# Attention and routed feed-forward on eight cores: another order in the start, in the routing stage and in the tail

## The chip, the cores and the metric

The kernel runs on one Trainium2 chip, on 8 cores at once. Four batches of 512 tokens are split over the cores: two cores share a batch, and each computes 256 output rows, but works with all 512 tokens as keys. The cores do not exchange data. The metric is the device time in microseconds, that of the slowest core; a lower time is better.

## The reference

For x of shape (4, 512, 128):

```python
xn = layernorm(x)
out = x + attention(xn) + ffn(xn)

# attention: 16 heads of 8 columns, with a bias by relative distance
q, k, v = split(xn @ w_qkv.T)
scores = q @ k.T * 8 ** -0.5 + rel_bias_table[bucket(key - query)]
attention = softmax(scores) @ v @ w_proj.T + b_proj

# ffn: normalizes again, then four routed networks q, k, v and f
def fff(t, tree):                  # depth 8: 255 nodes, 256 leaves of width 16
    node = 0
    for _ in range(8):
        node = 2 * node + 1 + (t @ nw[node] + nb[node] > 0)
    leaf = node - 255
    return act(t @ w1[leaf] + b1[leaf]) @ w2[leaf] + b2[leaf]
q, k, v = fff(z, "q"), fff(z, "k"), fff(z, "v")        # relu
y = z + softmax(q @ k.T / sqrt(128)) @ v
ffn = y + fff(y, "f")                                  # gelu
```

The bias depends on the distance alone and is constant beyond 91 positions on either side. Each token has leaf weights of its own: 16 x 128 values of w1 and 16 x 128 of w2, in each of the four trees.

## The kernel before

**Tiles.** A tile is 128 tokens, one to a partition. Trees q and f have 2 tiles on a core, k and v have 4: 12 tiles. For each tile two gathers by GpSimd (`fetch_in`, `fetch_out`) bring a row of w1 (2064 values) and one of w2 (2176 values) per token, some 1.06 and 1.11 MB, in four buffers each (`g1`, `g2`). A leaf unit is one of the 16 hidden columns: VectorE multiplies a 128 x 128 piece of w1 by the tokens and sums (`leaf_in`, L353). ScalarE applies the relu (`rectify`, L555) or gelu. The rows of w2 are multiplied by the hidden values, 10 of 16 by GpSimd (`products`, L218) and 6 by ScalarE (`scale`, L550), and TensorE sums the 16 pieces and b2 with identity matmuls (`fold_first` L793, `fold_rest` L804, in the tail `last_fold` L901).

**Start.** SyncE loads x, the one-hot matrix of the distance buckets, the table, constants and far biases. ScalarE loads the nodes, their biases, the paths and the weights. TensorE makes the bias line from the table (L642), ScalarE copies it (L469), SyncE writes it to DRAM and reads it back skewed into `strip` (L186), 16 heads x 310 columns per partition; GpSimd fills the other 330 columns of each head, which are constant (L227). VectorE and ScalarE normalize.

**Routing.** For a tree, TensorE multiplies the tokens by all nodes (`logits`, L655), VectorE turns the logits into bits (`decide`, L321), TensorE follows the paths (`follow`, L664), ScalarE marks the leaf (`leaves`, L491), TensorE reads its number (`numbers`, L676) and VectorE writes the index (`numbers`, L327). Keys and queries of the attention are made between these steps (`keys`, `queries`) and split into two parts, the high one by ScalarE, the rest by VectorE (`keys_rest` L332, `queries_rest` L338).

**Loop.** There are 32 units of one head and 128 queries. A unit has a score matmul (`scores`, L730) and a row maximum with the bias on VectorE (`row_max`, L384); ten of them (`LEAD`) run ahead of slot 0. A slot t has `scores(t + 10)`, the transposed scores (`scores_t`, L753, with strip L757 or L760), an exponential on ScalarE, and its share of leaf units, folds, values (L774) and output transposes. The tables `READY`, `FOLD_FIRST`, `FOLD_REST` and `SCORES2_AT` follow from `LEAF_SLOTS`. After slot `ROUTE_AT - 1` y is computed, tree f is routed and its gathers begin; the slots that are left follow. In the tail come the f leaves, the last products, the last folds and the projection (L914).

Each engine works its instructions off in the order in which its function issues them; what stands behind a waiting instruction waits too.

## Time and profile before

| | us |
|---|---|
| runs | 185.66, 185.83, 187.86 |
| median | 185.83 |
| profiled execution | 187.85 |
| its spans, cores 0 to 7 | 182.5, 180.6, 179.2, 182.4, 186.0, 181.3, 186.0, 181.5 |
| busy on core 4: PE, DVE, ACT, POOL | 152.0, 99.9, 69.4, 68.4 |

The page and all rows below are of core 4. PE is TensorE's matmuls, PEld its weight loads, DVE VectorE, ACT ScalarE, POOL GpSimd, SP SyncE. Times count from the span's start. L is a line of the kernel before. A matmul of 32-bit data appears as two records, so that counts in the trace are twice those of the program.

### The profile page before, as it was taken

How to read it: one execution, taken by the hardware profiler on the slowest of the kernel's cores; microseconds unless marked ns; L12 is line 12 of the kernel's file. 1: busy time of each engine (PE TensorE's matmuls, PEld its weight loads, DVE VectorE, ACT ScalarE, POOL GpSimd, SP SyncE). 2: the span in 40 equal slices, each digit the busy share in tenths (PEclk: the TensorE clock that was granted, in tenths of full speed). 3: DMA queues.
4: the chain of work that ended last, by engine and by line, in shares of the span. 5: the costliest groups of instructions: out<-in, count | busy, mean ns of one | idle time of the engine just before them, and what ended most of it. 6: DMA issues, size and time to landing. Idle time of an engine off the chain costs nothing.

```text
span 186.0 us, 2725 instructions; the slowest of 8 cores (179.2 to 186.0 us)
## 1 busy us (share of the span) xinstructions
PE 152.0 (82%) x910; PEld 109.5 (59%) x910; DVE 99.9 (54%) x528; ACT 69.4 (37%) x194; POOL 68.4 (37%) x57
## 2 busy tenths in 40 slices
PE   4098997999999699988799979498799969830895
PEld 0025553455679496967677758276697836510894
DVE  0167466866996559667739448564500043299110
ACT  3037554102364326436125523624741013734500
POOL 3004998750067217747063414013040006105400
PEclk9999999655557999999999999859999999995599
DMA  5817780799999992999845942000000002996000
GB/s 92 230 40 134 169 286 0 248 279 307 308 324 354 326 340 90 280 304 332 286 201 178 285 133 116 0 5 0 2 0 4 0 0 50 309 292 283 4 0 28
DMA packets 7918, 30.77 MB, mean 165 GB/s; under 512 B 944, under 2 KB 4448, under 8 KB 4832
## 3 DMA queue, kind: packets, MB, share of 16 engines
q0 software_dynamic: 3456, 26.05, 43.2%
q1 hardware_dynamic: 3296, 3.17, 6.8%
q10 hardware_dynamic: 1152, 1.38, 3.1%
q8 instruction: 7, 0.11, 0.3%
q14 instruction: 7, 0.06, 0.1%
HBM read 30.44 MB, written 0.16 MB: 164 GB/s over the span
## 4 chain that ended last, share of the span: by engine, by line
PE 67%; DVE 13%; ACT 8%; DMA 8%; issue 3%; SPq 0%; DVEq 0%
PE ps L804 12%; PE ps L793 11%; PE ps L757 8%; PE ps L730 6%; DVE g L353 6%; PE ps L901 5%; DMA tab_s<-in_table 4%; DMA g<-in_w1b,idx 4%; PE ps L760 3%; PE ps L774 3%; PE ps L753 3%; PE ps L655 2%; ACT g L550 2%; DVE ps L384 2%; PE ps L738 2%
## 5 line engine op out<-in xcount | busy, mean ns | idle before, releaser
L218 POOL TENSOR_TENSOR g<-g,act_h 128x640 f32<-128x640 f32 x24 | 29.8, 1261 | 66.2 <-ACT act_h L555 53.1
L353 DVE CUSTOM_DVE_ANT_0 g<-g,ps 128x128 f32<-128x128 f32 x160 | 44.8, 344 | 0.0
L384 DVE CUSTOM_DVE_ANT_0 ps<-ps,strip 128x512 f32<-128x512 f32 x32 | 22.3, 700 | 27.2 <-PE ps L730 27.0
L550 ACT ACTIVATE g<-g,act_h 128x128 f32<-128x128 f32 x72 | 22.2, 392 | 2.9 <-DMA g<-in_w2b,idx 2.8
L757 PE MATMUL ps<-strip,cst 128*128 128x256 f32 x64 | 20.9, 455 | 0.0
L730 PE MATMUL ps<-ks,qs 32*128 32x512 f32 x32 | 19.7, 624 | 0.6 <-DVE maxes L384 0.6
L539 ACT ACTIVATE pt<-ps 128x512 f32<-128x512 f32 x16 | 9.5, 597 | 27.4 <-PE ps L757 27.4
L200 POOL DMA_INDIRECT g<-in_w1b,idx x12 | 11.8, 983 | 19.6 <-DVE idx L327 17.3
L227 POOL TENSOR_SCALAR strip<-far_s 128x592 f32<-128x592 f32 (+1 forms) x2 | 13.8, 6887 | 14.2 <-DVE warm L311 14.2
L753 PE MATMUL ps<-qa,ks 32*128 32x256 f32 x64 | 18.0, 364 | 0.7 <-ACT pt L543 0.4
L353 DVE DVE_READ_ACCUMULATOR2_ANT hid<- 128x1 f32 x192 | 15.9, 83 | 0.0
L793 PE MATMUL ps<-cst,g 128*128 128x128 f32 x84 | 12.5, 307 | 2.8 <-ACT kT L564 2.1
L757 PEld LDWEIGHTS ps<-strip,cst 128*128 128x128 f32 x64 | 12.3, 214 | 3.7 <-issue 0.7
L804 PE MATMUL ps<-cst,g 128*128 128x128 f32 x120 | 14.5, 276 | 0.0
L804 PEld LDWEIGHTS ps<-cst,g 128*128 128x128 f32 x120 | 14.0, 192 | 0.5 <-issue 0.4
L200 POOL DMA_INDIRECT g<-in_w2b,idx x12 | 11.3, 944 | 8.2 <-PE ps L804 5.7
L793 PEld LDWEIGHTS ps<-cst,g 128*128 128x128 f32 x84 | 11.2, 214 | 4.8 <-ACT kT L564 3.0
L730 PEld LDWEIGHTS ps<-ks,qs 32*128 32x128 f32 x32 | 7.2, 226 | 10.7 <-DVE maxes L384 4.8
L353 DVE CUSTOM_DVE_ANT_0 g<-g,y 128x128 f32<-128x128 f32 x32 | 10.8, 410 | 4.3 <-DMA g<-in_w1b,idx 4.3
L753 PEld LDWEIGHTS ps<-qa,ks 32*128 32x128 f32 x64 | 10.8, 210 | 3.4 <-issue 1.4
L542 ACT ACTIVATE pt<-ps 128x128 f32<-128x128 f32 x16 | 4.4, 277 | 22.1 <-PE ps L760 22.1
L793 PE MATMUL ps<-g,cst 128*128 128x128 f32 x56 | 8.6, 315 | 2.1 <-ACT kT L564 1.1
(133 smaller groups left out, 211.4 us busy)
## 6 DMA issues: line engine op xcount, KB each, us to landing
strip<-bias_t SPq DMA_DIRECT2D x1, 2480.0 KB, 15.2
nodes<-in_nw ACTq DMA_DIRECT2D x1, 512.0 KB, 6.4
acc<-in_x SPq DMA_DIRECT2D x1, 256.0 KB, 7.7
wk_s<-in_wk ACTq DMA_DIRECT2D x1, 256.0 KB, 7.4
wq_s<-in_wq ACTq DMA_DIRECT2D x1, 256.0 KB, 8.0
g<-in_w1b,idx POOLq DMA_INDIRECT x12, 10.0
g<-in_w2b,idx POOLq DMA_INDIRECT x12, 11.5
cst<-in_cf SPq DMA_DIRECT2D x1, 130.0 KB, 7.3
```

Source lines behind the costliest of these rows:

```text
L200: pool.indirect_dma_start(out=buf[n % bufs][:], out_offset=None, in_=src[:, :], in_offset=bass.IndirectOffsetOnAxis(ap=idx[:, n:n + 1], ax ...
L218: G.tensor_tensor(w, w, act_h[:, n, first:first + count].unsqueeze(2).to_broadcast([P, count, P]), ALU.mult).then_inc(S["mul2"], 1)
L227: G.tensor_scalar(strip[:, :, first:end], far_s[:, k, :].unsqueeze(2).to_broadcast([P, H, end - first]), -1.0, None, ALU.mult).then_inc(S[ ...
L353: last = V.tensor_tensor_reduce(out=w[:, k, :], in0=w[:, k, :], in1=tokens, scale=1.0, scalar=g1[slot][:, LW * P + k:LW * P + k + 1], op0= ...
L384: V.tensor_tensor_reduce(out=b_, in0=b_, in1=strip[:, h, P * qt:P * qt + NS], scale=1.0, scalar=HIGHEST, op0=ALU.add, op1=ALU.min, accum_o ...
L539: A.activation(p[:, 0:NS], bank(ST_B[0]), ACT.Exp, scale=-1.0).then_inc(S["ex"], 1)
L550: last = A.activation(w, w, ACT.Copy, scale=act_h[:, n, k:k + 1])
L730: T.matmul(bank(SB_[u % 2]), qs[HR * j:HR * j + HR, g, qt * P:(qt + 1) * P], ks[HR * j:HR * j + HR, g, :], start=True, stop=True).then_inc ...
L753: T.matmul(ps[:, b_, i * NQ:(i + 1) * NQ], ks[HR * j:HR * j + HR, g, k * P:(k + 1) * P], qa[HR * j:HR * j + HR, g % 2, :], start=i == 0, s ...
L757: last = T.matmul(ps[:, b_, i * NQ:(i + 1) * NQ], ident, strip[:, head, i * P:i * P + NQ], start=False, stop=i == 1)
L793: T.matmul(quarter(FB, 0), *((w, ident) if t in "kq" else (ident, w)), start=k == LW, stop=False)
L804: last = T.matmul(quarter(FB, 0), *((w, ident) if t in "kq" else (ident, w)), start=False, stop=k == POOLED - 1)
```

## The change

- ScalarE issues its loads (nodes, their biases, paths, key and query weights) only when x has arrived.
- The far fill of `strip` goes from GpSimd (two instructions) to VectorE (five: four of 4 heads x 293 columns, one of 16 heads x 37), around `numbers("q")`. GpSimd's first instructions after its memsets are the gathers.
- The copy of xn2 into its accumulator bank goes ahead of the q bits. The banks of accumulator memory are reassigned, so that keys and queries have banks of their own in part, and some waits go.
- Seven of the ten first scores and row maxima stand between the steps of the k and v routings, with 12 leaf units of tile 0 (`BEFORE`). VectorE waits for strip (`d_u`) ahead of `row_max(0)`, which now comes ahead of `decide("k")`.
- `LEAF_SLOTS` is 22 instead of 24, and with it `ROUTE_AT` 24 instead of 26.
- In the tail GpSimd does 5 of a tile's 16 products, VectorE 5 (its multiplier copied into accumulator memory first), ScalarE 6. Half of the last tile's leaf units come behind the last normalization. ScalarE copies `attT` ahead of `scale`, and TensorE projects ahead of the last folds, with filler matmuls on `idle` between.

```diff
-LEAF_SLOTS = 24
+LEAF_SLOTS = 22
+BEFORE = 12
@@ leaf_units
-    n = EARLY_TILES * LW
-    return [divmod(c, LW) for c in range(s * n // LEAF_SLOTS, (s + 1) * n // LEAF_SLOTS)] if s < LEAF_SLOTS else []
+    n = EARLY_TILES * LW - BEFORE
+    return [divmod(BEFORE + c, LW) for c in range(s * n // LEAF_SLOTS, (s + 1) * n // LEAF_SLOTS)] if s < LEAF_SLOTS else []
@@ banks
-        LOGIT = {"q": (0, 1), "k": (5, 6), "v": (5, 6), "f": (7, 5)}
-        PATH = {"q": (3, 4), "k": (2, 4), "v": (2, 4), "f": (7, 5)}
-        ID_B = {"q": 7, "k": 7, "v": 7, "f": 6}
-        KB, QB, VB = (1, 3), 0, 6
+        LOGIT = {"q": (0, 1), "k": (5, 6), "v": (5, 6), "f": (5, 7)}
+        PATH = {"q": (3, 4), "k": (5, 6), "v": (5, 6), "f": (5, 7)}
+        ID_B = {"q": 2, "k": 2, "v": 2, "f": 6}
+        KB, QB, VB = (3, 3, 4, 4), (4, 3), 3
@@ gpsimd
-            pool.wait_ge(S["d_far"], 16)
-            pool.wait_ge(S["masks"], 1)
-            for k, first, end in ((0, 0, NEAR), (1, NEAR_END, SPAN)):
-                G.tensor_scalar(strip[:, :, first:end], far_s[:, k, :].unsqueeze(2).to_broadcast([P, H, end - first]),
-                                -1.0, None, ALU.mult).then_inc(S["filled"], 1)
...
                 products(n, 0, POOLED // 2)
-                products(n, POOLED // 2, POOLED - POOLED // 2)
@@ vector
+            dve.wait_ge(S["d_n"], 32)
+            dve.wait_ge(S["d_far"], 16)
+            decide("q")
+            for heads in (0, 4):
+                fill(1, NEAR_END, SPAN, heads, 4)
+            numbers("q")
+            for heads in (8, 12):
+                fill(1, NEAR_END, SPAN, heads, 4)
+            fill(0, 0, NEAR, 0, H)
+            keys_rest(0)
+            queries_rest(0)
             dve.wait_ge(S["zeroed"], 2)
             dve.wait_ge(S["d_u"], 16)
-            for u in range(LEAD):
+            row_max(0)
+            decide("k")
+            keys_rest(1)
+            row_max(1)
+            row_max(2)
+            keys_rest(2)
+            row_max(3)
+            numbers("k")
+            queries_rest(1)
+            decide("v")
+            row_max(4)
+            leaf_in(0, 0, 4, quarter(XB, 0))
+            keys_rest(3)
+            row_max(5)
+            leaf_in(0, 4, 4, quarter(XB, 0))
+            row_max(6)
+            leaf_in(0, 8, 4, quarter(XB, 0))
+            numbers("v")
+            for u in range(7, LEAD):
                 row_max(u)
...
+            def products(i):
+
+                n = EARLY_TILES + i
+                dve.wait_ge(S["g_act"], i + 1)
+                then(V.tensor_copy(ps[:, HB, i * LW:(i + 1) * LW], act_h[:, n, :]))
+                dve.wait_ge(G2[n % BUFS2], 16 * (n // BUFS2 + 1))
+                first, count_ = POOLED // 2, POOLED - POOLED // 2
+                w = units(g2[n % BUFS2], first, count_)
+                V.tensor_tensor(w, w, ps[:, HB, i * LW + first:i * LW + first + count_].unsqueeze(2).to_broadcast([P, count_, P]),
+                                ALU.mult).then_inc(S["mul1"], 1)
...
-            leaf_in(EARLY_TILES + 1, 0, LW, y[:, 1, :])
+            leaf_in(EARLY_TILES + 1, 0, LW // 2, y[:, 1, :])
             for t in range(HALF_HEADS, HALF_HEADS + PER_GROUP):
                 slot(t)
+            leaf_in(EARLY_TILES + 1, LW // 2, LW // 2, y[:, 1, :])
+            products(0)
+            products(1)
@@ scalar
+            act.wait_ge(S["d_x"], 16)
             act.dma_start(nodes[:], nw).then_inc(S["d_n"], 16)
@@ tensor
+            keep_busy(PRB, 4)
+            pe.wait_ge(S["attT_sb"], 1)
+            for q in range(QT):
+                last = T.matmul(quarter(PRB, q), attT[:, q * P:(q + 1) * P], wp_s[:], start=True, stop=True)
+            last.then_inc(S["proj"], 1)
             for i in range(QT):
-                pe.wait_ge(S["mul2"], products_before(EARLY_TILES + i) - 1)
+                keep_busy(SB_[0], 4)
+                pe.wait_ge(S["mul2"], 2 * EARLY_TILES + i + 1)
                 last_fold(i, [LW] + list(range(POOLED // 2)))
-                pe.wait_ge(S["mul2"], products_before(EARLY_TILES + i))
+                pe.wait_ge(S["mul1"], i + 1)
                 last_fold(i, range(POOLED // 2, POOLED))
```

**GpSimd, the start, before.** The two rows of L227 are the fill; g_0 and g_1 are the buffers of the q tiles.

```order
8 L223 MEMSET v 128x672
9 L227 ISA
10 L227 TENSOR_SCALAR strip<-far_s 128x16x37
11 L227 TENSOR_SCALAR strip<-far_s 128x16x293
12 L200 DMA g_0<-in_w1b,idx 128x2064
13 L200 DMA g_0<-in_w2b,idx 128x2176
```

**VectorE, the routing, of the change.** L318 is `decide`, L310 the fill, L324 `numbers`, L329 and L335 the remainders of keys and queries, L364 `row_max`, L307 the copy of xn2.

```order
28 L307 COPY ps<-xn 128x512
29 L318 TENSOR_SCALAR bits<-ps,nbs 128x256 x2
30 L310 TENSOR_SCALAR strip<-far_s 128x4x293 x2
31 L324 TENSOR_SCALAR idx<-ps 128x2
32 L310 TENSOR_SCALAR strip<-far_s 128x4x293 x2
33 L310 TENSOR_SCALAR strip<-far_s 128x16x37
34 L329 SCALAR_TENSOR_TENSOR ks<-ks,mk,ps 128x512
35 L335 SCALAR_TENSOR_TENSOR qs<-qs,cst,ps 128x512
36 L364 ISA ps,maxes<-ps,strip 128x512
```

The fill stands around the q numbers, and the first row maximum stands ahead of the k bits.

**TensorE, from the k logits to the values, before.** L655 is `logits`, L683 `keys`, L689 `queries`, L664 `follow`, L676 `numbers`, L730 `scores`, L856 the attention's v.

```order
13 L655 MATMUL ps<-xn2T,nodes 128x512 x2
14 L683 MATMUL ps<-xnT,wk_s 128x512
15 L689 MATMUL ps<-xnTr,wq_s 128x256 x2
16 L664 MATMUL ps<-bits,cbt 128x512 x4
17 L655 MATMUL ps<-xn2T,nodes 128x512 x2
18 L676 MATMUL ps<-cbt,leafT 128x1 x8
19 L683 MATMUL ps<-xnT,wk_s 128x512
20 L664 MATMUL ps<-bits,cbt 128x512 x4
21 L730 MATMUL ps<-ks,qs 128x512
22 L676 MATMUL ps<-cbt,leafT 128x1 x8
23 L730 MATMUL ps<-ks,qs 128x512
24 L856 MATMUL ps<-wv_s,xnT 128x128 x4
```

The same stretch of the change, with L704 `keys`, L708 `queries`, L678 `logits`, L687 `follow`, L699 `numbers` and L740 `scores`:

```order
14 L740 MATMUL ps<-ks,qs 128x512 x2
15 L687 MATMUL ps<-bits,cbt 128x512 x4
16 L740 MATMUL ps<-ks,qs 128x512
17 L704 MATMUL ps<-xnT,wk_s 128x512
18 L740 MATMUL ps<-ks,qs 128x512
19 L699 MATMUL ps<-cbt,leafT 128x1 x8
20 L708 MATMUL ps<-xnTr,wq_s 128x256 x2
21 L678 MATMUL ps<-xn2T,nodes 128x512 x2
22 L740 MATMUL ps<-ks,qs 128x512
23 L704 MATMUL ps<-xnT,wk_s 128x512
24 L740 MATMUL ps<-ks,qs 128x512
25 L687 MATMUL ps<-bits,cbt 128x512 x4
```

From the third score on, each waits for a row maximum, and the k paths, the v logits and the later keys stand behind scores.

## Rows read from the trace of the kernel before

**Rows 1.** Busy time by stretch: us, busy and instructions by engine, clock, DMA share, GB/s.

```profile
16.00:32.00 16.00, 14.23 (x70) 7.75 (x69) 9.40 (x19) 8.26 (x15) 15.01 (x4) 1.00 0.63 165
32.00:43.00 11.00, 10.09 (x26) 5.28 (x25) 8.04 (x23) 1.39 (x6) 6.48 (x7) 0.60 0.86 254
43.00:58.00 15.00, 15.00 (x48) 10.56 (x48) 11.84 (x77) 5.44 (x15) 5.21 (x5) 0.50 1.00 320
58.00:80.00 22.00, 20.57 (x164) 16.93 (x165) 15.41 (x94) 10.68 (x34) 10.89 (x11) 1.00 0.83 271
...
162.00:173.00 11.00, 2.62 (x35) 1.39 (x36) 10.66 (x64) 4.05 (x11) 2.56 (x2) 0.74 0.75 258
```

**Rows 2.** Timeline of VectorE and ScalarE, start: start us, us, instruction, [idle before].

```profile
8.49 0.87 DVE L265 BATCH_NORM_STATS2 bns<-acc 128x6 f32<-128x128 f32 x4 [8.49 <-DMA acc<-in_x]
...
11.26 0.19 ACT L471 ACTIVATE st<-st 128x8 f32<-128x8 f32 x1
```

**Rows 3.** Timeline of GpSimd: the fill and the first gather.

```profile
16.50 13.75 POOL L227 TENSOR_SCALAR strip<-far_s 128x592 f32<-128x592 f32 x2 [14.18 <-DVE warm L311]
30.43 1.15 POOL L200 DMA_INDIRECT g<-in_w1b,idx  x1 [0.18 <-issue]
```

**Rows 4.** DMA issues: what, queue, KB, us from issue to landing.

```profile
strip<-bias_t SPq DMA_DIRECT2D x1, 2480.0 KB, 15.2
...
bpb<-in_bp ACTq DMA_DIRECT2D x1, 64.0 KB, 10.0
...
bias_t<-pt SPq DMA_DIRECT2D x1, 27.3 KB, 1.8
```

**Rows 5.** Timeline of SyncE's and ScalarE's queues: when two transfers are issued.

```profile
13.18 0.38 SPq L186 DMA_DIRECT2D strip<-bias_t  x1
...
13.87 0.48 ACTq L481 DMA_DIRECT2D bpb<-in_bp  x1
```

**Rows 6.** Timeline of VectorE, routing and first row maxima; the last is slot 0's.

```profile
19.25 0.16 DVE L327 TENSOR_SCALAR idx<-ps 128x2 int32<-128x2 f32 x1 [1.82 <-PE ps L676]
...
23.35 1.40 DVE L321 TENSOR_SCALAR bits<-ps,nbs 128x512 bf16<-128x512 f32 x2
...
32.69 0.70 DVE L384 CUSTOM_DVE_ANT_0 ps<-ps,strip 128x512 f32<-128x512 f32 x1 [0.48 <-PE ps L730]
...
42.72 0.69 DVE L384 CUSTOM_DVE_ANT_0 ps<-ps,strip 128x512 f32<-128x512 f32 x1
```

**Rows 7.** Chain that ended last: the first fold; pieces of slots 24 and 25.

```profile
54.00 3.21 PE ps L793 x14
...
136.12 0.43 PE ps L753 x2
136.55 1.06 PE ps L757 x4
...
140.27 0.42 PE ps L760 x2
140.69 1.86 PE ps L774 x32
```

**Rows 8.** The same chain: the f gather, and leaf units of tile 9.

```profile
154.22 7.26 DMA g<-in_w1b,idx
...
168.97 0.27 DVE g L353
169.25 1.26 DVE g L353
```

**Rows 9.** Timeline of GpSimd and TensorE in the tail.

```profile
169.06 2.56 POOL L218 TENSOR_TENSOR g<-g,act_h 128x640 f32<-128x640 f32 x2 [10.12 <-DMA g<-in_w2b,idx]
...
164.59 0.44 PE L781 MATMUL ps<-cst,og 128*128 128x128 f32 x2 [0.51 <-ACT og L603]
172.75 1.22 PE L895 MATMUL ps<-cst,att 128*128 128x128 f32 x4 [7.72 <-DVE att L392]
...
179.80 3.96 PE L901 MATMUL ps<-g,cst 128*128 128x128 f32 x34
```

More of the change, by code:

```diff
@@ L314, in _, with fill @@
             V.tensor_copy(xn2T[:, NQ:NS], quarter(OTHER_B, 0, KT - QT)).then_inc(S["xn2T_sb"], 1)
+            dve.wait_ge(S["xn2T_sb"], 2)
+            dve.wait_ge(S["ln_xn2"], KT)
+            V.tensor_copy(bank(XB), xn2[:].rearrange("p t c -> p (t c)"))
+            def fill(k, first, end, heads, n):
+                V.tensor_scalar(strip[:, heads:heads + n, first:end],
+                                far_s[:, k, heads:heads + n].unsqueeze(2).to_broadcast([P, n, end - first]), -1.0, None, ALU.mult)
             def decide(t):
@@ L338, in queries_rest @@
                 V.scalar_tensor_tensor(both, both.bitcast(F32), cst[:, C_LQ:C_LQ + 1],
-                                       bank(QB).rearrange("p (g q) -> p g q", q=NQ), ALU.mult, ALU.add
+                                       bank(QB[pair]).rearrange("p (g q) -> p g q", q=NQ), ALU.mult, ALU.add
                                        ).then_inc(S["q_split"], 1)
@@ L357, in leaf_in @@
                     last.then_inc(S["red"], 1)
-            dve.wait_ge(S["d_n"], 32)
-            decide("q")
-            numbers("q")
-            keys_rest(0)
-            queries_rest(0)
-            keys_rest(1)
-            decide("k")
-            keys_rest(2)
-            queries_rest(1)
-            numbers("k")
-            decide("v")
-            keys_rest(3)
-            dve.wait_ge(S["bit"], 5)
-            V.tensor_copy(bank(XB), xn2[:].rearrange("p t c -> p (t c)"))
-            numbers("v")
             def row_max(u):
@@ L509, in _ @@
             keys_high(1)
+            leaves("k")
             keys_high(2)
             queries_high(1)
-            leaves("k")
             keys_high(3)
@@ L714, in _ @@
             queries(0)
-            keys(1)
-            logits("k", xn2T)
-            keys(2)
-            queries(1)
-            follow("k")
-            logits("v", xn2T)
-            numbers("k")
-            keys(3)
-            follow("v")
             def scores(u):
@@ L845, in slot @@
                     fold_first(FOLD_FIRST[t])
-            pe.wait_ge(S["k_split"], NG)
+            logits("k", xn2T)
+            pe.wait_ge(S["k_split"], 1)
+            keys(1)
+            pe.wait_ge(S["q_split"], 1)
+            scores(0)
+            scores(1)
+            follow("k")
+            scores(2)
+            keys(2)
+            scores(3)
+            numbers("k")
+            pe.wait_ge(S["k_split"], 2)
+            queries(1)
+            logits("v", xn2T)
+            scores(4)
+            pe.wait_ge(S["k_split"], 3)
+            keys(3)
+            scores(5)
+            follow("v")
+            scores(6)
+            numbers("v")
             pe.wait_ge(S["q_split"], 2)
-            scores(0)
-            numbers("v")
-            scores(1)
             pe.wait_ge(S["d_w"], 16 * 3)
-            pe.wait_ge(S["bit"], 6)
             for i in range(KT):
@@ L857, in _ @@
             last.then_inc(S["v_ps"], 1)
-            for u in range(2, LEAD):
+            for u in range(7, LEAD):
                 scores(u)
-            pe.wait_ge(S["leaf"], 6)
+            pe.wait_ge(S["k_split"], NG)
             max_rows(0)
             pe.wait_ge(S["v_sb"], 1)
+            pe.wait_ge(S["idx_sb"], 3)
             for t in range(ROUTE_AT):
@@ L910, in _ @@
                 last_fold(i, range(POOLED, LW)).then_inc(S["f_fold"], 1)
-                if i == 0:
-                    pe.wait_ge(S["attT_sb"], 1)
-                    for q in range(QT):
-                        last = T.matmul(quarter(PRB, q), attT[:, q * P:(q + 1) * P], wp_s[:], start=True, stop=True)
-                    last.then_inc(S["proj"], 1)
 def bucket_of(distance):
```

34 lines of the change are left out of this document (13 added, 21 removed).

## The prediction

> **What bounds the kernel now.** I read the page first, then the stretches, then the start, the loop and the tail instruction by instruction, all on core 4, one of the two cores that end last. The page gives TensorE 67% of the chain, but in stages with different limits. While the tokens are routed (16 to 32 us) TensorE is busy for 14.23 us of 16 at the full clock, 2.4 GHz. From 32 to 43 us it works in turns with VectorE and the granted clock falls (mean 0.60). From 43 to 58 us it has no pause and runs at 1.2 GHz (0.50) [rows 1]: at the full level these 15.0 us would be 7.5. The loop after it is TensorE's. Then come the last routing, the wait for its gathers, and a tail in which the folds wait for scaled weights.
>
> Three things set the start. x is in SBUF when VectorE begins at 8.49, and ScalarE's first square root is at 11.26 [rows 2]. GpSimd fills strip from 16.50 for 13.75 us and begins the first gather at 30.43 [rows 3], although the q numbers existed from 19.25 on [rows 6]. The transfer of strip's middle is issued at 13.18 [rows 5] and takes 15.2 us [rows 4], so it is there at 28.4, ahead of the first row maximum at 32.69 [rows 6]. In the kernel before, this transfer has nothing to gate.
>
> **x ahead of the weights.** ScalarE's five loads now wait for x. x is 256 KB; the strip transfer moved 2480 KB in 15.2 us, which makes 1.6 us for x, and a transfer of only 27 KB takes 1.8 us from issue to landing [rows 4], so x, issued at 0.7, is there at about 4.2. ScalarE then issues its five loads (some 2.4 us) and takes the square root at about 7.2, so everything up to the q routing moves forward by 11.26 - 7.2 = 4.1 us. Bounds: 2 us if x shares with the other loads of SyncE's queue, 5 if it doesn't. The weights are asked for 3.4 us later, but are needed from 11.5 on. By itself this ends nothing sooner: what it carries forward is the strip transfer, 13.2 - 4.1 = 9.1.
>
> **The fill on VectorE.** Per partition 16 x 330 = 5280 values. VectorE did two of 512 in 1.40 us [rows 6], so 1.3 ns a value and 6.7 us; from below, half of that; from above, GpSimd's 13.75. I take 6.7, the price on the same engine. The xn2 copy (0.7) is now ahead of the q bits. So: q bits done at 14.0, two fills, q numbers at 17.1, first gather at 17.2 instead of 30.43; three more fills, keys and queries, and VectorE stands at its first row maximum at 22.3. The fill costs nothing as long as strip's middle is later than that; if that cover goes, up to 6 us of it is on the path.
>
> **The strip transfer becomes the gate.** The row maxima are now between the routings on VectorE's in-order queue: behind row_max(0), which waits for strip, stand decide("k"), decide("v") and keys_rest(1) to (3), and TensorE and ScalarE wait for those. Alone the transfer lands at 9.1 + 15.2 = 24.3. But the gathers begin at 17.2, on the same DMA engines: four of them hold 4.34 MB, at the 320 GB/s of the loop [rows 1] 13.6 us, 3.3 for one. What sharing does to a transfer is seen in bpb: 64 KB, issued at 13.87 [rows 5] beside strip's middle, took 10.0 us [rows 4]. Most of strip's rows should be through by 19, so I add half a turn of one gather: 24.3 + 1.7 = 26.0. From below 24; from above all four gathers go first: 19 + 13.6 = 33. The Trainium skill, "DMA: Bandwidth & Descriptors", Queues, rings and completion order, says that an engine goes round-robin between queues and drains a whole packet of descriptors from one before it switches. By that, bpb's 10.0 us are turns spent behind strip, and strip would now wait one or two gather turns, 27 to 30.
>
> **From strip to the first slot.** Before: row_max(0) at 32.69, slot 0 (row_max(10)) at 42.72 [rows 6], 10.0 us. Now VectorE has in that stretch ten row maxima at 0.70 and two decisions at 1.40 [rows 6], three key and one query remainders of 512 at the decisions' 0.70, 12 leaf units at 0.27 [rows 8]: 7.0 + 2.8 + 2.8 + 3.2 = 15.8. Then TensorE takes the maxima in and VectorE splits off max_rest, as before: an estimate of 2, since of the 10.0 the ten maxima are at least 7. With another 2 of waits on the chains bits, paths, leaves, numbers: 20. So slot 0 at 26.0 + 20 = 46.0, against 42.7: **+3.3**. The 12 leaf units are not lost: they are what lets the loop end two slots sooner.
>
> **Folds two slots sooner, at which clock.** During the slots ahead of the folds TensorE stayed at 1.2 GHz though never idle; it is at full clock from 58 us on [rows 1], after the first fold had begun at 54.00 [rows 7]. From slot 0 at 42.7 on, four slots passed until then, 2.8 us each. The folds now start two slots sooner, so 5.6 us at half clock fall away, worth 2.8: **-2.8**. Bounds: 0, and 7.5 if TensorE stays at full clock up to the loop.
>
> **Two slots behind the last routing.** Leaf units per slot stay at 6.7 (148/22, before 160/24), so y is ready after slot 23, not 25. Slots 24 and 25 leave that path: 0.43 + 1.06 + 0.43 + 0.42 and the values of group 2, 1.86 [rows 7]: **-4.2**. They then lie in the wait for the gather, 7.26 us [rows 8] of which TensorE used nearly all: its last output transposes, before at 164.59 to 165.03 [rows 9], come 4.2 later relative to the gather. VectorE now wants them half way through tile 9, 6.6 us after the gather: a stall of about 1 us, counted next.
>
> **The tail.** Call L the landing of tile 8's first gather, 161.5 [rows 8]. Before, the last fold ends at 179.80 + 3.96 [rows 9] = L + 22.3. Now: tile 8 (4.3) and half of tile 9 (2.2), stall and normalization to L + 8.2, second half 2.2. Two leaf units took 1.26 instead of 0.27 beside GpSimd's products [rows 8, 9]; of one product instead of two I count 1.0. So hid is done at L + 11.4. VectorE's share (copy, 640 values at 1.3 ns) makes 12.4. ScalarE copies attT, then scales 8 until 11.3 and 9 until 13.5. TensorE projects early, folds 8 from L + 11.0, waits for VectorE at 12.3, ends at 14.5; four fillers 0.9; fold 9 takes 3.96: L + 19.3. With the closing addition equal: **-3.0**. Bounds: -1 if the folds run at half clock as before (the engine had sat idle 7.72 us ahead of L895 [rows 9], and the clock of 162 to 173 was 0.74 [rows 1]), -4.5 if nothing stalls.
>
> **The sum.** 3.3 - 2.8 - 4.2 - 3.0 = -6.7 us on an execution of 187.85 us (span 186.0 and 1.85 around it): 181.1. The median of the runs, 185.83, is 2.0 lower: **179.1 us**.
>
> **Rivals.** All are settled by when slot 0 begins. The other terms make -10.0, so slot 0 at 49 or sooner gives over 2% (3.7 us, about what a measurement of this kernel tells from no change), at 56.4 or later over 2% slower.
>
> *A, the forecast:* slot 0 near 46, 177 to 182. For it: the idx wait of 11 us on GpSimd is real and gone. Chance 0.45.
>
> *B, the clock in the interleaved stage, no change:* TensorE sits idle from about 22 until strip is there, then has some 10 us of routing, key, value and score matmuls. If it does them at 1.2 GHz, they are 20, and VectorE waits for them: slot 0 at 26 + 25 = 51 to 54, 184 to 187. For it: rows 1, where a stage with turns dropped to half clock and stayed there. The Trainium skill, "TensorE: Matmul & The Clock Gate", HAM oscillation, names the DMA wait between bursts as what throttles the engine; the trace agrees, 0.74 around the idle 7.72 us. Against: dense logits and keys may bring it back midway. Chance 0.27.
>
> *C, strip behind the gathers, slower:* all four gathers pass first, strip lands at 33, and at half clock slot 0 is at 33 + 25 = 58: 58 - 42.7 - 10.0 = +5.3, 191 us. Place: row_max(0) on VectorE; it decides from a landing of about 31 on. For it: bpb's 10.0 us. Against: strip has an eight-microsecond start. Chance 0.13.
>
> *D, all overlaps:* strip at 24.3, TensorE at full clock throughout: slot 0 at 42.3, then -0.4 - 7.5 - 4.2 - 4.5 = -16.6, 169. For half of it, 175. Chance 0.15.
>
> **Numbers.** The likeliest is 179.1. Faster by over 2% are A and D, 0.60; within 2% B, 0.27; slower C, 0.13. The range 172 to 188 leaves out C and the far half of D.
>
> **What would show it.** VectorE's first instruction at about 4; the first gather at 17; VectorE idle ahead of the first row maximum on DMA strip, some 4 us; slot 0 (the eleventh row maximum) at 46; the clock up again three slots later; y two slots sooner; no GpSimd product pair in the tail. Wrong would make it: a strip transfer above 20 us, a clock of 0.50 from 22 to 50, or idle time of VectorE behind the k and v logits.

## The result: slower by 8%

| | before | changed |
|---|---|---|
| runs, us | 185.66 to 187.86 | 201.80, 202.49, 204.54, 206.84 |
| median | 186.70 | 203.51 |
| profiled spans, cores 0 to 7 | 179.2 to 186.0 | 196.0 to 200.0 |

The ratio is 1.0825, with a 95% interval of 1.0684 to 1.0967 (it is formed without runs in which one half of the chip was disturbed). I had forecast 179.1 us, and faster with a chance of 0.60. The rows below are of core 4 of the changed kernel. The page's second section first, 40 slices of 5 us, and the lines of section 6 that answer to [rows 4]:

```profile
PE   5969000089979998869997798949978788988795
...
DVE  2696000344985956855679646643760013249820
...
PEclk9999755555965599979999999995899996999999
DMA  4769999301997159297808896000000000399300
...
strip<-bias_t SPq DMA_DIRECT2D x1, 2480.0 KB, 25.9
...
acc<-in_x SPq DMA_DIRECT2D x1, 256.0 KB, 3.1
```

For 18 us, slices 4 to 7, TensorE and VectorE do nothing while the DMA engines work; then these do nothing for two slices while the engines work. Busy time by stretch says the same (columns as in [rows 1]):

```profile
20.00:38.00 18.00, 0.43 (x2) 0.00 (x0) 0.00 (x0) 0.50 (x1) 0.94 (x1) 0.57 0.89 308
38.00:50.00 12.00, 9.21 (x22) 4.24 (x24) 6.59 (x15) 2.66 (x4) 1.92 (x3) 0.51 0.08 17
50.00:62.00 12.00, 9.98 (x38) 5.11 (x37) 9.84 (x42) 3.34 (x9) 1.83 (x2) 0.78 0.99 291
```

VectorE's timeline (start, us, instruction, idle time before it and what ended it), to be read against [rows 2, 6]; the last row is slot 0:

```profile
3.89 0.87 DVE L255 BATCH_NORM_STATS2 bns<-acc 128x6 f32<-128x128 f32 x4 [3.89 <-DMA acc<-in_x]
...
13.48 1.44 DVE L310 TENSOR_SCALAR strip<-far_s 128x1172 f32<-128x1172 f32 x2
15.39 0.16 DVE L324 TENSOR_SCALAR idx<-ps 128x2 int32<-128x2 f32 x1 [0.47 <-PE ps L699]
15.47 2.02 DVE L310 TENSOR_SCALAR strip<-far_s 128x1172 f32<-128x1172 f32 x3
...
38.31 0.70 DVE L364 CUSTOM_DVE_ANT_0 ps<-ps,strip 128x512 f32<-128x512 f32 x1 [19.52 <-DMA strip<-bias_t]
...
38.93 1.40 DVE L318 TENSOR_SCALAR bits<-ps,nbs 128x512 bf16<-128x512 f32 x2
...
61.60 0.69 DVE L364 CUSTOM_DVE_ANT_0 ps<-ps,strip 128x512 f32<-128x512 f32 x1
```

The k decision (38.93), whose logits TensorE had ready at 19 us, stands behind the row maximum that waits 19.52 us for strip. SyncE's queue and GpSimd's give the reason, with [rows 3, 5] beside them:

```profile
6.79 0.33 SPq L181 DMA_DIRECT2D bias_t<-pt  x1
12.23 0.38 SPq L183 DMA_DIRECT2D strip<-bias_t  x1
```

```profile
15.84 1.38 POOL L197 DMA_INDIRECT g<-in_w1b,idx  x1 [13.51 <-DVE idx L324]
17.52 0.94 POOL L197 DMA_INDIRECT g<-in_w2b,idx  x1 [0.30 <-issue]
18.76 0.94 POOL L197 DMA_INDIRECT g<-in_w1b,idx  x1 [0.31 <-issue]
20.01 0.94 POOL L197 DMA_INDIRECT g<-in_w2b,idx  x1 [0.30 <-issue]
47.47 0.94 POOL L197 DMA_INDIRECT g<-in_w1b,idx  x1 [26.53 <-DVE idx L324]
```

Four gathers follow strip by 3.6 us. By the same trace the third lands 16.0 us after its issue at 18.76 and the fourth 17.8 us after 20.01, at 37.8; strip lands at 38.2, last by 0.4 us, and on the other cores, where the trace has both landings, strip and the fourth gather end within 0.5 us of each other. So the chain that ended last holds two transfers:

```profile
6.79 5.43 DMA bias_t<-pt
12.23 25.95 DMA strip<-bias_t
```

Where the time went, core 4 (in brackets the median of the eight cores):

| | before | changed |
|---|---|---|
| first row maximum | 32.69 (32.5) | 38.31 (38.7) |
| slot 0 | 42.72 (42.4) | 61.60 (62.7) |
| slot 0 to y | 106.1 (103.7) | 102.3 (101.0) |
| y to the first f leaf | 12.7 (12.4) | 14.3 (12.8) |
| first f leaf to the last addition | 22.3 (21.5) | 19.6 (19.8) |
| span | 186.0 | 200.0 |

Slot 0 comes 18.9 us later, the rest gives back 4.9.

### The profile page after: what moved, and what is told of

Read it like the earlier page. It is cut to its first block, busy times and chain, and to the rows that moved or that the text cites. A ratio compares the mean times of both kernels' runs of the same rounds, so it can differ in the third digit from the quotient of the medians.

```text
span 200.0 us, 2750 instructions; the slowest of 8 cores (196.0 to 200.0 us)
## 1 busy us (share of the span) xinstructions
PE 154.4 (77%) x919; PEld 109.4 (55%) x922; DVE 102.9 (51%) x537; ACT 69.2 (35%) x194; POOL 52.2 (26%) x53
## 3 DMA queue, kind: packets, MB, share of 16 engines
q0 software_dynamic: 3456, 26.05, 39.9%
## 4 chain that ended last, share of the span: by engine, by line
PE 61%; DMA 17%; ACT 10%; DVE 6%; issue 4%; ACTq 1%; DVEq 0%
DMA strip<-bias_t 13%; PE ps L803 11%; PE ps L814 9%; PE ps L767 8%; ACT g L573 5%; PE ps L740 4%; PE ps L927 4%; PE ps L784 4%; PE ps L763 3%; PE ps L770 3%; DMA bias_t<-pt 3%; PE ps L678 2%; PE ps L659 2%; ACT pt L562 2%; PE ps L748 2%
## 5 line engine op out<-in xcount | busy, mean ns | idle before, releaser
L364 DVE CUSTOM_DVE_ANT_0 ps<-ps,strip 128x512 f32<-128x512 f32 x32 | 22.3, 698 | 51.1 <-PE ps L740 31.5
L215 POOL TENSOR_TENSOR g<-g,act_h 128x640 f32<-128x640 f32 x22 | 27.2, 1255 | 69.3 <-ACT act_h L578 56.0
L687 PE MATMUL ps<-bits,cbt 128*128 128x256 bf16 (+1 forms) x15 | 4.2, 413 | 21.4 <-DVE bits L318 21.4
L767 PE MATMUL ps<-strip,cst 128*128 128x256 f32 x64 | 20.0, 439 | 0.0
L740 PE MATMUL ps<-ks,qs 32*128 32x512 f32 x32 | 17.7, 559 | 1.3 <-DVE maxes L364 1.3
L763 PE MATMUL ps<-qa,ks 32*128 32x256 f32 x64 | 17.2, 349 | 0.3 <-DVE qa L341 0.3
L803 PE MATMUL ps<-cst,g 128*128 128x128 f32 x84 | 13.3, 321 | 4.1 <-ACT qT L585 2.4
L803 PEld LDWEIGHTS ps<-cst,g 128*128 128x128 f32 x84 | 12.1, 228 | 6.2 <-ACT qT L585 3.0
L687 PEld LDWEIGHTS ps<-bits,cbt 128*128 128x128 bf16 x16 | 1.6, 116 | 23.4 <-DVE bits L318 21.0
L814 PE MATMUL ps<-cst,g 128*128 128x128 f32 x120 | 14.4, 275 | 0.0
L814 PEld LDWEIGHTS ps<-cst,g 128*128 128x128 f32 x120 | 14.0, 192 | 0.1
L514 ACT ACTIVATE leafT<-ps,cst 128x256 bf16<-128x256 f32 (+1 forms) x8 | 4.4, 578 | 27.5 <-PE ps L687 27.5
L740 PEld LDWEIGHTS ps<-ks,qs 32*128 32x128 f32 x32 | 6.5, 205 | 12.7 <-issue 8.2
L565 ACT ACTIVATE pt<-ps 128x128 f32<-128x128 f32 x16 | 4.4, 277 | 23.5 <-PE ps L770 23.5
L763 PEld LDWEIGHTS ps<-qa,ks 32*128 32x128 f32 x64 | 10.2, 199 | 3.1 <-issue 1.9
## 6 DMA issues: line engine op xcount, KB each, us to landing
strip<-bias_t SPq DMA_DIRECT2D x1, 2480.0 KB, 25.9
```

Of the source, the lines that this page charges most:

```text
L215: G.tensor_tensor(w, w, act_h[:, n, first:first + count].unsqueeze(2).to_broadcast([P, count, P]), ALU.mult).then_inc(S["mul2"], 1)
L364: V.tensor_tensor_reduce(out=b_, in0=b_, in1=strip[:, h, P * qt:P * qt + NS], scale=1.0, scalar=HIGHEST, op0=ALU.add, op1=ALU.min, accum_o ...
L740: T.matmul(bank(SB_[u % 2]), qs[HR * j:HR * j + HR, g, qt * P:(qt + 1) * P], ks[HR * j:HR * j + HR, g, :], start=True, stop=True).then_inc ...
L763: T.matmul(ps[:, b_, i * NQ:(i + 1) * NQ], ks[HR * j:HR * j + HR, g, k * P:(k + 1) * P], qa[HR * j:HR * j + HR, g % 2, :], start=i == 0, s ...
L767: last = T.matmul(ps[:, b_, i * NQ:(i + 1) * NQ], ident, strip[:, head, i * P:i * P + NQ], start=False, stop=i == 1)
L803: T.matmul(quarter(FB, 0), *((w, ident) if t in "kq" else (ident, w)), start=k == LW, stop=False)
```

## The experiments

Theory S says that gathers slow strip's transfer on the DMA engines they share, and that the routings wait behind it on VectorE. Rival T blames the interleaved stage and its clock, rival G says that early gathers are the gain and must not be given up. Each time is a median; the kernel before ran beside them at 187.3, 187.2, 187.3 and, for the last two, 186.8.

**Gathers behind strip (191.36, single runs 187.56 to 204.98).**

```diff
             G.memset(v9[:], 1.0).then_inc(S["zeroed"], 1)
+            pool.wait_ge(S["d_u"], 16)
             for n in range(4):
```

> The changed kernel with one more wait: GpSimd waits for strip's middle ahead of its first gather. Theory S (the gathers of the q tiles slow the strip transfer on the shared DMA engines, and strip gates the k and v routings on VectorE): the transfer takes some 15 us again instead of 25.9, lands at about 27, slot 0 begins at 27 + 23 = 50 instead of 61.6, and the time falls by 11 us to about 191. Rival T (TensorE's half clock in the interleaved stage and the stage's own chains set slot 0): the time stays within 3 us of 202. Rival G (the gathers were the gain): the later gathers leave VectorE waiting for leaf weights, and the time stays at 202 or rises.

Page, then VectorE, of this kernel's slowest core:

```profile
strip<-bias_t SPq DMA_DIRECT2D x1, 2480.0 KB, 13.2
```

```profile
24.46 0.70 DVE L365 CUSTOM_DVE_ANT_0 ps<-ps,strip 128x512 f32<-128x512 f32 x1 [5.06 <-DMA strip<-bias_t]
```

The transfer takes 13.2 us (10.9 to 13.8 over the cores) instead of 25.9, and slot 0 is at 47.8 in the median of the cores instead of 62.7, for a first gather 9 us later. S holds. Whether the kernel is still slower than before isn't settled: the median is 4 us above it, but the four runs go from 187.56 to 204.98. Slot 0 is still 5.4 us later in the median of the cores (47.8, before 42.4): from strip to slot 0 it needs 23.2 us on its slowest core (24.46 to 47.70), where before the first row maximum and slot 0 lay 10.0 apart [rows 6].

**Strip in four transfers, by four heads, each with its semaphore (184.86; ratio 0.9794, 0.9713 to 0.9875).**

```diff
-            sp.dma_start(strip[:, :, NEAR:NEAR_END], ...).then_inc(S["d_u"], 16)
+            for g in range(NG):
+                sp.dma_start(strip[:, HG * g:HG * g + HG, NEAR:NEAR_END], ...).then_inc(S[f"d_u{g}"], 16)
```

> The changed kernel with the strip transfer cut in four by groups of four heads, each with a semaphore of its own; row_max(0) waits for the first quarter, row_max(8), (16) and (24) for the others. Theory S: the first quarter is through before the gathers start, lands at 16 to 19, VectorE never waits 19.5 us, slot 0 begins at about 42, and the time falls to 180 to 184. Rival T: the first row maximum is early but slot 0 stays above 50 because the stage itself takes over 25 us; 190 or more.

VectorE, core 4:

```profile
20.56 0.70 DVE L367 CUSTOM_DVE_ANT_0 ps<-ps,strip 128x512 f32<-128x512 f32 x1 [1.82 <-DMA strip<-bias_t]
```

The gathers stay at 15.8; the first row maximum waits 1.8 us instead of 19.5, and on the seven other cores the 1.6 us that it waits are put down to TensorE's scores. That alone takes away the loss and a little more. Slot 0 is at 43.7 in the median of the cores, not above 50 as T expected. This run also prices the clock, since its cores run one program and differ much in it. Busy time by stretch, core 4 and then core 5 (the column after the last bracket is the clock):

```profile
20.00:28.00 8.00, 5.75 (x13) 1.60 (x12) 4.10 (x9) 2.51 (x4) 0.89 (x1) 0.62 1.03 304
28.00:36.00 8.00, 8.00 (x25) 3.79 (x25) 5.94 (x19) 1.86 (x3) 3.75 (x4) 0.74 1.00 315
```

```profile
20.00:28.00 8.00, 5.97 (x26) 2.67 (x25) 6.12 (x14) 3.12 (x5) 1.39 (x2) 1.00 0.99 323
28.00:36.00 8.00, 6.05 (x30) 2.70 (x28) 8.00 (x38) 2.78 (x8) 3.27 (x4) 0.93 0.98 312
```

From the first row maximum to slot 0 core 5 needs 19.2 us (20.46 to 39.63), core 4 23.3 (20.56 to 43.88). So my 20 us were right for the full level of 2.4 GHz, and the half one costs 4 more, close to rival B's 25. In the changed kernel every core was at 0.50 when that stage began, and TensorE, idle since about 20 us, took up its work some 20 us later. One experiment further down, with matmuls put into that idle time, shows the same in the late stage itself.

**Row maxima behind the k and v routings, as in the kernel before (202.37).**

```diff
-            row_max(0)
             decide("k")
...
             numbers("v")
+            for u in range(5):
+                row_max(u)
```

On TensorE `scores(2)` to `scores(6)` go behind the values in the same way.

> The changed kernel with the row maxima behind the k and v routings again on VectorE and TensorE (leaf units of tile 0 stay ahead of slot 0). Theory S with its second half (what costs is the queue behind row_max(0), not the late strip alone): the k gathers begin at about 25 instead of 47.5, strip lands at 38 or later since the k gathers join, slot 0 comes 13 us after strip instead of 23, at 51 to 58, and the time is 192 to 197. If only strip's landing counted, 200 or more. If the transfer were not slowed by gathers, strip at 28 and the time below 186.

A miss: I had thought that taking the routings out from behind strip would give back most (192 to 197). But the k numbers, now at 24.11, release four more gathers, and these go ahead of strip too. VectorE, core 4, and below it core 6 of the same run:

```profile
29.23 0.16 DVE L324 TENSOR_SCALAR idx<-ps 128x4 int32<-128x4 f32 x1 [1.06 <-PE ps L696]
49.53 0.70 DVE L364 CUSTOM_DVE_ANT_0 ps<-ps,strip 128x512 f32<-128x512 f32 x1 [20.13 <-DMA strip<-bias_t]
```

```profile
29.86 0.70 DVE L364 CUSTOM_DVE_ANT_0 ps<-ps,strip 128x512 f32<-128x512 f32 x1 [1.06 <-DMA strip<-bias_t]
...
42.07 0.69 DVE L364 CUSTOM_DVE_ANT_0 ps<-ps,strip 128x512 f32<-128x512 f32 x1
```

Strip needs 36.7 us with eight gathers beside it (29.9 to 39.8 over the cores where the trace has it), 25.9 with four, 13.2 with none (the first kernel above). On core 6 it landed at 29.8 in spite of the same order of instructions, and that core ended at 180.1 us, the others at 191.6 to 200.2. Two of the other three runs of this kernel have such a core too, each time another (179.2 and 177.1 us, where the slowest took 200.9 and 197.6). Why it was spared is open. For the loss itself the run is the clearest: with the routings out of its way the loss stays as long as the transfer is late, and on the core where strip came early it is gone.

**Both: routings first and gathers behind strip (184.46; ratio 0.9827, 0.9755 to 0.9898).** The two edits above together.

> The changed kernel with VectorE's row maxima behind the k and v routings, as in the kernel before, and GpSimd's first gather behind strip's transfer. Theory S (the loss is strip's transfer, slowed by gathers, in front of the routings): strip lands at 24 to 25, the routings end at 29 as in the run with routings first alone, ten row maxima (7.0), 12 leaf units (3.2) and max_rest (2) follow, slot 0 at 39 to 42, 102 us from there to y, 37 behind it: span 178 to 181, 180 to 183 us. Rival T (the loss lies in the interleaved stage itself at half clock, not in the transfer): the same gain or more, 178 to 181, since nothing is interleaved. Rival G (an early first gather is the gain): 185 to 188, since the first gather starts at 25 instead of 16.

Strip took 11.9 to 13.5 us, the routings ended near 29, and slot 0 stood at 40.9 to 44.4 (S: 39 to 42). The time is 1.5 us above what S gave and just below G's 185 to 188. GpSimd's first gather was at 24.83 on the slowest core. Slot 0 is 20 us sooner with gathers 9 us later than in the changed kernel: early gathers bought nothing that comes near their price (against G). T's gain beyond S did not come either. But the order of the routings is not free. Beside the first kernel above, which differs in it alone, slot 0 is 5.6 us sooner (median of the cores 42.2 against 47.8): that is what interleaving costs when strip lands at about 25 and the gathers wait for it.

**Strip in four and the first gather behind the first part (186.43, 182.42 to 186.62).**

```diff
+            pool.wait_ge(S["d_u0"], 16)
             for n in range(4):
```

> The changed kernel with strip's middle in four transfers of four heads, and GpSimd's first gather behind the first of these. Theory S (gathers that share the DMA engines delay strip): the first part now lands without a gather beside it, at 16 to 18 instead of 20.56, the later parts share with gathers that are not needed at once; the gathers start at about 17 to 18 instead of 16, which is soon enough; 182 to 185, no worse than the four transfers alone (184.86) and perhaps 1 to 2 us better. Rival G (an early first gather is itself worth time): 1 to 2 us worse than the four transfers alone.

The first row maximum stood at 20.2 to 21.2 as without the wait (20.3 to 21.4), and the first gathers came at 16.9 to 20.8, up to 3 us later than expected. No gain; the median is 1.6 us worse, as G said, but the runs of the two overlap and don't separate them.

**Key and query weights behind the second square root, strip in four (184.87).**

```diff
-            act.dma_start(wk_s[:], wk).then_inc(S["d_qk"], 16)
-            act.dma_start(wq_s[:], wq).then_inc(S["d_qk"], 16)
...
             A.activation(st[:, 2:4, :], st[:, 0:2, :], ACT.Sqrt).then_inc(S["rt_out"], 1)
+            act.dma_start(wk_s[:], wk).then_inc(S["d_qk"], 16)
+            act.dma_start(wq_s[:], wq).then_inc(S["d_qk"], 16)
```

> The changed kernel with strip's transfer in four parts (as in the split experiment, 184.9 us) and ScalarE's loads of key and query weights behind its first square root. In the changed kernel the bias line's write of 27 KB takes 5.4 us beside the weight loads, against 1.8 before. Theory: that write is slowed by the 512 KB of weights issued just ahead of it; with them behind it, it takes 2 to 4 us, the first part of strip lands 2 to 3 us sooner, and the time is 182 to 184. If the nodes (512 KB) are what slows it: no difference to the split alone, or 1 us slower because the weights come late.

From the issue of `bias_t`'s write to that of strip 4.2 us pass on the slowest core (7.00 to 11.21), and 4.0 to 5.6 over the cores, where the changed kernel has 4.7 to 5.4: at most a small part of the delay is these two loads. The next run, in which none of ScalarE's loads waits for x, has 1.5 to 2.0 there, the kernel before 1.5 to 2.1. The time is the same, and couldn't show more: the first row maximum waited for TensorE, as on seven cores without the move.

**No wait for x ahead of ScalarE's loads (204.2, 202.36 to 206.67).**

```diff
-            act.wait_ge(S["d_x"], 16)
             act.dma_start(nodes[:], nw).then_inc(S["d_n"], 16)
```

> The changed kernel without ScalarE's wait for x: all loads are issued at once as before. VectorE begins at 8.5 instead of 3.9 and the q numbers are 4 us later, so the gathers start at about 20. The bias line's write takes 1.8 us again, so that strip is issued at about 13, 1 us later than now, but has 7 us instead of 3.6 before the first gather begins. Theory S: strip lands sooner than 38, at 30 to 36, and the time is 195 to 201, although x comes later. If strip's landing depended on its issue alone: 203 or more.

Missed: on the slowest core strip was issued at 13.19 and the first gather at 20.41, 7.2 us behind it instead of 3.6, and yet the transfer took 26.8 us:

```profile
40.10 0.70 DVE L364 CUSTOM_DVE_ANT_0 ps<-ps,strip 128x512 f32<-128x512 f32 x1 [16.74 <-DMA strip<-bias_t]
```

Over the cores whose landing the trace has it took 14.0 to 26.8, with starts of 7.0 to 7.9 us, and the cores ended between 184.6 and 201.3. Twice the start didn't protect the transfer on the slow cores. What decides between the cores is open.

**Fillers on TensorE while strip is awaited (206.85).** 80 matmuls on `idle` after `scores(1)`.

> The changed kernel with 80 filler matmuls on TensorE (512 columns, 16-bit, 0.21 us each) between the first two scores and the k paths, 17 of the 20 us in which it sits idle for strip. Theory S puts the 12 us from strip's landing to the old place of slot 0 on the landing alone, and the clock is the rest: in the changed kernel TensorE is at 1.2 GHz from the landing at 38 until about 49, and 23.3 us pass from the first row maximum to slot 0. If the clock is worth what rows say (TensorE's matmuls in 40.8 to 48 at half price), the stage shortens by 3 to 5 us and the time falls to 197 to 199. If VectorE's own work bounds the stage: within 1 us of 202.

```profile
42.66 1.89 PE L687 MATMUL ps<-bits,cbt 128*128 128x512 bf16 x4 [4.71 <-DVE bits L318]
```

This is core 1, the slowest. The fillers kept the clock at 1.00 until 40 us, but ended before strip was there, and from 38 to 50 it was 0.60 in the mean. Seven cores idled 3.0 to 4.7 us, and six of them needed 23.5 to 24.1 us from the first row maximum to slot 0. On core 3 strip was there at 37.0, the pause was 1.5 us, and the clock stayed:

```profile
39.19 1.04 PE L687 MATMUL ps<-bits,cbt 128*128 128x512 bf16 x4 [1.48 <-DVE bits L318]
```

```profile
38.00:50.00 12.00, 10.31 (x49) 4.85 (x49) 10.59 (x34) 4.50 (x7) 3.74 (x4) 1.00 0.35 120
```

It needed 18.8 us (37.11 to 55.92) and ended at 192.7, the slowest at 201.1. So for the median time the experiment failed, but on this core it prices the clock in the late stage at about 5 us.

**The changed kernel with the tail of before (205.06; ratio 1.0915, 1.084 to 1.0991).** Products, scale, projection and last folds as they were.

> The changed kernel with the tail of the kernel before (GpSimd does 10 products, VectorE none, the last leaf units in one piece, ScalarE scales ahead of attT, the projection between the folds, no fillers). My step on the tail says that the new one is worth 3 us: 3 slower than the changed kernel, about 205. If the tail gives nothing: within 1 us of 202.

1.6 us above the changed kernel, y to the end 37.9 on its slowest core instead of 36.1. The intervals overlap, but from the first f leaf to the last addition every core needs 21.6 or 21.7 us, where the changed kernel has 19.8 in the median; the pair with and without the new tail further down says the same.

**The kernel before with x ahead alone (183.14; ratio 0.9762, 0.9675 to 0.9849).**

```diff
+            act.wait_ge(S["d_x"], 16)
             act.dma_start(nodes[:], nw).then_inc(S["d_n"], 16)
```

> The kernel before with one edit of the change: ScalarE's loads wait for x. The head step says 4.1 us for everything up to the q numbers, and GpSimd's fill and the gathers move with it. Expected: VectorE begins at 4, the fill at 12, the first gather at 26, the time 181 to 183 (3 to 4.5 us less). The bias line's write takes 4 to 5.5 us instead of 1.8, as in the changed kernel, so strip's middle is issued only 1 us earlier, but lands at about 27, ahead of its first use. If the late strip or weights ate the gain: 185 or more.

```profile
4.10 0.87 DVE L265 BATCH_NORM_STATS2 bns<-acc 128x6 f32<-128x128 f32 x4 [4.10 <-DMA acc<-in_x]
...
28.30 0.70 DVE L384 CUSTOM_DVE_ANT_0 ps<-ps,strip 128x512 f32<-128x512 f32 x1 [0.48 <-PE ps L731]
```

```profile
12.12 13.75 POOL L227 TENSOR_SCALAR strip<-far_s 128x592 f32<-128x592 f32 x2 [9.81 <-DVE warm L311]
26.05 1.15 POOL L200 DMA_INDIRECT g<-in_w1b,idx  x1 [0.18 <-issue]
```

One line gives 4.1 us, and slot 0 is at 38.3. Strip (12.00 + 13.4 = 25.4) lands before the gathers begin at 26.05 and before the row maxima (core 5, the slowest). The slow fill on GpSimd holds the gathers back just long enough to leave strip the DMA engines.

**The two slots in the changed order.** `LEAF_SLOTS = 24` in the kernel with four transfers (186.01; ratio 0.9844, 0.9736 to 0.9953) and in the one with routings first and gathers behind strip (189.58, 188.82 to 192.96).

> The changed kernel with strip's middle in four transfers and LEAF_SLOTS at 24, as before. The same question in the order of the changed kernel: 7.0 us by my prediction (189 to 192), 3.8 by the difference of the profiles (187 to 189), under 2 if something else than the slots made that difference (184 to 187).

> As the kernel with routings first and gathers behind strip, with LEAF_SLOTS at 24, as before. It prices the two slots. If the two slots are worth what my prediction gave them (2.8 at half clock and 4.2 behind the routing), y comes 7.0 us later after slot 0 (109 instead of 102); if only what the difference of before and after shows, 3.8 (106); if other things than slots made even that difference (12 leaf units done ahead), under 2 us, and the time is the same within 1%.

From slot 0 to y the first needs 101.0 to 104.2 us (median of cores 101.3), the same as with 22 slots (101.0 to 102.4). The second needs 101.1 to 109.2, median 104.1, with 22 slots 101.0 to 102.4. One order prices the two slots at nothing in this stretch (1.2 us in the medians of the times), the other at 2.8 us (5.1 in the times): neither gives 7.0. The long stretches go with the clock: core 3 of the second needs 101.1 us at a mean of 0.95, core 5 109.2 at 0.87, with the same waits of TensorE.

**x ahead and the new tail on the kernel before (181.25; ratio 0.9690, 0.9658 to 0.9722), and the same with 22 slots and no leaf unit ahead of slot 0 (177.85; ratio 0.9365, 0.9300 to 0.9430).**

> The kernel before with x ahead of ScalarE's loads and the new tail: the two parts that the experiments so far show as gains, and neither the fill on VectorE nor the interleaving. If the tail is worth on this order what it is in the changed kernel (y to the end of the span 34.6 to 36 instead of 36.0 to 37.4, and 205.06 against 202.4 with the old tail), 1.5 to 2.7 us below the kernel with x ahead alone (183.14): 180 to 182. Rival: the new tail needs the two slots behind the last routing to fill the wait for the gathers, and gives under 1 us here: 182.5 to 184.

> The same with LEAF_SLOTS 22 instead of 24, all 160 early leaf units inside the slots (none ahead of slot 0). It prices the two slots alone. By my prediction's terms 7.0 us less (174 to 176); if the difference of before and after from slot 0 to y (2.6 in the median of the cores) comes from the slots, 178 to 180; if it came from the 12 leaf units ahead of slot 0, the same time as the kernel without it within 1 us, or up to 1 us slower, since VectorE then has 7.3 leaf units in a slot.

The tail is worth 1.9 us (183.14 to 181.25), without the two slots as well. The two slots are worth 3.4 us in the medians (the five runs with them go from 174.19 to 183.02) and 6.1 by the two ratios (0.9690 and 0.9365); from slot 0 to y they take the median core from 103.7 to 98.5 (97.3 to 101.2). This is where the prediction's 7.0 was nearest. Busy time from slot 0 to y, core 2 of the kernel with 22 slots, then core 0 of the changed kernel:

```profile
38.37:135.86 97.49, 87.34 (x595) 70.27 (x595) 61.22 (x375) 41.24 (x130) 36.24 (x32) 0.93 0.58 195
```

```profile
62.58:163.52 100.94, 88.13 (x595) 71.27 (x595) 58.22 (x351) 41.58 (x130) 36.26 (x32) 0.92 0.48 136
```

The same 595 matmul records, but TensorE is idle for 12.8 us instead of 10.2. (Core 2 is one of four that need 97.3 to 97.5 us, at 1.00 from 80 to 100 us. Cores 0, 3 and 4 of the same kernel need 100.7 to 101.2 at 0.86 and 0.87 there. Core 0 is idle for the same 10.2, so this difference is the clock's.) The waits of that stretch in the changed kernel name the longest one (us in total, times, longest):

```profile
PE ps L823 <- ACT pT L601: 2.9, 1, 2.9
```

TensorE waits there for an exponential of y's softmax, and the chain around it is

```profile
133.99 1.74 ACT g L573 x6
...
135.88 0.50 ACT pT L601
136.38 0.04 issue
136.42 1.76 PE ps L823 x2
```

so the exponential stands behind six scale pieces of a w2 tile in ScalarE's queue. The wait goes with the tables of folds, and neither the twelve units ahead of slot 0 nor the two slots bring it alone. It is in the kernel before as well:

```profile
PE ps L813 <- ACT pT L578: 2.6, 1, 2.6
```

| `LEAF_SLOTS` | start of before, no unit ahead of slot 0 | changed start, twelve units ahead |
|---|---|---|
| 24 | 2.6 (before; x ahead with the new tail) | none (both kernels of the pair above) |
| 22 | none (the last kernel) | 2.9 (changed; strip in four; both edits) |

Each entry is the same on all eight cores of the kernels named. The twelve units were never tried apart from the changed start. So either change takes the wait away and the two together bring it back, which is part of why the two slots gave so little in the changed order. What else sets the 101 us there is not traced.

This last kernel beats both: 174.19 to 183.02 us in five runs, its profiled cores at 170.4 to 176.0.

## Why the prediction was wrong

**The failed step is "The strip transfer becomes the gate".** It named the mechanism and priced the landing at 26.0 us; measured 38.2. The term that was mis-sized is the sharing with the gathers, 1.7 us in the prediction; the transfer took 25.9 us instead of 15.2, and 10.9 to 13.8 with the gathers held back. Three sizes went wrong, all to the same side:

- *When strip is issued.* I carried the whole 4.1 us of x forward to the strip transfer, 13.2 to 9.1. The write of `bias_t` ahead of it was issued 4.6 us sooner (6.79, before 11.38), but took 5.4 us instead of 1.8 [rows 4], because the loads of ScalarE, now later, run beside it (1.5 to 2.0 us between the two issues where they don't wait for x). Strip went out at 12.23.
- *When the gathers come.* I took the fill at 6.7 us (1.40 for two of 512 values makes 7.2); it took 3.5 (1.44 + 2.02), close to my lower bound, half of it. The q numbers came at 15.39 instead of 17.1. Together strip's start was 3.6 us instead of 8.1, and "most of strip's rows should be through by 19" fell: from 12 to 16 the DMA engines moved only 68 GB/s. The start alone doesn't explain the loss: with 7.2 us of it, in the run without the wait for x, the slowest core's strip landed at 40.0.
- *How they share.* I added half a turn of one gather, 1.7 us. Measured, strip ends after everything: from 12 to 38.2 the engines moved 6.9 MB, which is strip's 2.54 and four gathers' 4.34. At the loop's 320 GB/s these bytes alone take 21.6 us, to 33.8; after the slow first 4 us the rest moved at 300. The last rows before the landing:

```profile
32.00:35.00 3.00, 0.00 (x0) 0.00 (x0) 0.00 (x0) 0.00 (x0) 0.00 (x0) 0.50 0.94 334
35.00:38.20 3.20, 0.00 (x0) 0.00 (x0) 0.00 (x0) 0.00 (x0) 0.00 (x0) 0.50 0.56 215
```

The last gather landed only 0.4 us ahead of strip, so the lower rate at the end is not strip's alone. The 10.0 us of `bpb` beside strip [rows 4] was the row that warned: 64 KB issued at 13.87 were there at 23.9, while strip took until 28.4. I read it and priced strip's own delay at a sixth of that. The Trainium skill, "DMA: Bandwidth & Descriptors", Queues, rings and completion order, lets the engines take a packet of descriptors from each queue in turn. By that rule strip's short rows (310 values of a head, 1.2 KB) get less in each turn than a gather's (8.3 KB); the trace agrees in the order of the ends (37.8 and 38.2 us), and only that was seen. My 27 to 30 by that rule counted turns of whole gathers, not bytes in a turn.

**Rival C was what happened** in its place, its condition (a landing of 31 or later) and its sign. Its picture, "all four gathers pass first", is only half right: strip and the last gather shared the engines to the end. Its 191 us, a span 5.3 longer, was still short; the span grew by 14.0. Of these 8.7, 3.6 are slot 0 at 61.6 instead of 58 (the landing 5.2 later, the stage 1.7 shorter), 3.2 the two slots, 1.6 the f routing and gather, 0.3 the tail. Its chance of 0.13 rested on "strip has an eight-microsecond start".

**From strip to slot 0: 20 us predicted, 23.3 measured** (38.31 to 61.60). The clock made the difference, rival B's mechanism: 19.2 us on a core at the full level, 18.8 on the core with fillers. The rows 0.50 and 0.51 from 24 to 50 are what I had said would show it.

**Folds sooner and two slots behind the last routing: -7.0 predicted, -3.8 measured** on core 4, -2.6 in the median. In the order of before the two slots give 5.1 in the median from slot 0 to y. In the changed order, with twelve units ahead of slot 0, they give 0.1 and 2.8: I called the units "not lost", and did not look at where ScalarE's pieces fall with both changes. The wait of 2.9 us for the exponential is one part; the rest is open.

**The stretch behind y** I left unchanged but for 1 us: 1.6 longer on core 4, mostly the f routing (5.9 instead of 4.9 us from y to its index), but only 0.4 in the median of the cores.

**The tail: -3.0 predicted, -2.7 measured** on core 4 (22.3 to 19.6, TensorE's last folds 3.96 us each, before 5.75 and 3.96), -1.6 in the median of the cores; 1.6 and 1.9 us in the two comparisons of times.

**x ahead: right where it stood alone**: VectorE begins on x at 3.9 (4.2 predicted), the first square root at 6.67 (7.2). "By itself this ends nothing sooner" was wrong for the kernel before, where it is worth 4.1 us, since there the fill, the gathers and the row maxima all hang on it.

With the measured terms the sum closes: +18.9 - 3.8 + 1.6 - 2.7 = +14.0, the difference of the spans.

## What to carry to other kernels

Before a transfer that gates an in-order queue is set beside others, add up all bytes that can be under way until its end, and price the case in which it ends last, as here; an earlier issue by itself is no protection (on core 4 a start of 3.6 us ended at 38.2, one of 7.2 at 40.0). Price the case in which a faster producer starts the others sooner. A slow step that seems to hold back a queue may be what keeps the DMA engines free: here a fill of 13.75 us on GpSimd did. Look for waits again after every change of a table: two changes that each take a wait away can bring it back together. Change such a schedule in single steps; x ahead, the tail and the two slots gained 5% together without the part that cost 8%.
